# A two-layer expert block: scatters into one table per choice, and a new order of the stage pieces

### Which function is being tuned?

```python
def ffn(x):                                  # T = 2048 tokens
    xn = xf * rsqrt(mean(xf * xf) + eps)
    topk_p, topk_i = top_k(softmax(xn @ router_w.T), 2)
    rw = topk_p / sum(topk_p)
    dispatch = first 320 tokens, in order, that chose the expert
    xg = xf[dispatch]
    eout = (silu(xg @ rg) * (xg @ ru)) @ rd
    routed = zeros.at[dispatch].add(eout * weight)
    return (silu(x @ sg) * (x @ su)) @ sd + routed

x = x + 0.5 * ffn(layernorm(x))
x = x + attn(layernorm(x))                   # 16 heads of 8; the scores are taken over features
x = x + 0.5 * ffn(layernorm(x))
```

### What does the change do?

There is one table of T + 128 rows for each of a token's two choices, one behind the other in DRAM, so that no row is written by two experts. The scatters are plain writes and no longer wait for those of the expert before; `yw` has three buffers in place of two, each with a semaphore of its own. `gathered` works out the row on VectorE (`home`), with one instruction more. `combine` and `finish` load two tables and add both, with one add more per chunk. Twice as many rows are zeroed at the start of a layer. Besides, the order of the pieces on all four engines is new: in the tables below only what stands near the parts named is shown.

```diff
-    (-4, "transpose", 0), (-1, "route", 0), (0, "rank", 0), (3, "transpose", 1), (5, "route", 1), (7, "transpose", 2),
-    (9, "rank", 1), (10, "route", 2), (12, "transpose", 3), (13, "rank", 2), (15, "route", 3), (18, "rank", 3),
+    (-4, "transpose", 0), (-2, "route", 0), (0, "transpose", 1), (2, "rank", 0), (4, "route", 1), (4, "transpose", 2),
+    (6, "rank", 1), (8, "transpose", 3), (13, "route", 2), (15, "rank", 2), (17, "route", 3), (21, "rank", 3),
...
-    (116, "combine", 0), (116, "a_stats", 0), (117, "a_var", 0), (120, "combine", 1), (120, "combine", 2),
-    (120, "a_stats", 1), (120, "a_stats", 2), (122, "a_var", 1), (122, "combine", 3), (124, "a_var", 2),
-    (124, "a_kq", 0), (124, "a_own", 0), (124, "a_exp", 0), (126, "a_norm", 0), (126, "a_kq", 1), (126, "a_own", 1),
...
-    (158, "rank", 7), (158, "place", 7), (251, "finish", 0), (253, "finish", 1), (255, "finish", 2),
-    (258, "finish", 3),
...
+    (117, "combine", 0), (117, "a_stats", 0), (118, "a_var", 0), (120, "combine", 1), (120, "combine", 2),
+    (120, "a_stats", 1), (121, "a_var", 1), (121, "a_stats", 2), (121, "a_kq", 0), (121, "a_var", 2),
+    (121, "a_own", 0), (124, "a_exp", 0), (125, "a_norm", 0), (125, "a_kq", 1), (125, "a_own", 1), (127, "a_exp", 1),
...
+    (130, "combine", 3), (130, "place", 4), (131, "transpose", 5), (133, "a_stats", 3), (133, "a_var", 3),
...
+    (156, "best", 7), (156, "choose", 7), (157, "rank", 7), (157, "place", 7), (252, "finish", 0), (254, "finish", 1),
+    (265, "finish", 2), (269, "finish", 3),
...
-    ("ffn_pow", 0), ("ffn_pow", 1), ("ffn_rms", 0), ("ffn_pow", 2), ("ffn_pow", 3), ("ffn_rms", 1), ("dispatch", 0),
-    ("ffn_rms", 2), ("dispatch", 1), ("ffn_rms", 3), ("dispatch", 2), ("dispatch", 3), ("add_outputs", 0, 0),
+    ("ffn_pow", 0), ("ffn_pow", 1), ("ffn_pow", 2), ("ffn_rms", 0), ("ffn_pow", 3), ("ffn_rms", 1), ("ffn_rms", 2),
+    ("dispatch", 0), ("dispatch", 1), ("ffn_rms", 3), ("dispatch", 2), ("dispatch", 3), ("add_outputs", 0, 0),
...
@@ -121,13 +121,14 @@
     ROW = H + 4
     COL_ID, COL_E0, COL_W1, COL_DW = H, H + 1, H + 2, H + 3
     FAR = 4096
+    TABLE = T + P
     LN_EPS = 1e-5
     RMS_EPS = 1.1920928955078125e-07
     SCALE = float(HEAD) ** -0.5
     HPP = 2
     PIECES = HT // HPP
     PIECE = HPP * 2 * P
-    RAW_RING, XG_RING, H_RING, XA_RING = 4, 6, 3, 3
+    RAW_RING, XG_RING, YW_RING, H_RING, XA_RING = 4, 6, 3, 3, 3
     SHARED, EXPERT = "shared", "expert"
@@ -182,7 +183,7 @@
         rows_dram = [nc.dram_tensor(f"rows_{l}", [E * CAP, ROW], F32, kind="Internal").ap() for l in range(LAYERS)]
-        sums_dram = [nc.dram_tensor(f"sums_{l}", [T + P, H], F32, kind="Internal").ap() for l in range(LAYERS)]
+        sums_dram = [nc.dram_tensor(f"sums_{l}", [TOP * TABLE, H], F32, kind="Internal").ap() for l in range(LAYERS)]
         cst = sb("cst", [P, 3 * P])
         ident, block_mask = cst[:, 0:P], cst[:, P:2 * P]
@@ -215,9 +216,11 @@
         xg = sb("xg", [P, XG_RING, NB, ROW])
         xgT_hi = sb("xgT_hi", [P, 2, CAP], F32R)
         xgT_lo = sb("xgT_lo", [P, 2, CAP], F32R)
+        first = sb("first", [P, NB])
         wsl = sb("wsl", [P, XG_RING, NB])
-        yw = sb("yw", [P, 2, NB, H])
-        sums = sb("sums", [P, 2, TPC, H])
+        home = sb("home", [P, XG_RING, NB], U32)
+        yw = sb("yw", [P, YW_RING, NB, H])
+        sums = sb("sums", [P, 2, TOP, TPC, H])
         stat = sb("stat", [P, LAYERS + 1, TILES, 6])
@@ -289,7 +292,7 @@
         dispatched = [sem(f"dispatched{l}") for l in range(LAYERS)]
         rows_in = [sem(f"rows_in{i}") for i in range(XG_RING)]
         xg_turned, xg_hi_done, xg_lo_done = sem("xg_turned"), sem("xg_hi_done"), sem("xg_lo_done")
-        added = sem("added")
+        scattered = [sem(f"scattered{i}") for i in range(YW_RING)]
         sums_in = [sem(f"sums_in{i}") for i in range(2)]
         combined = sem("combined")
         xa_turned, xaT_done = sem("xa_turned"), sem("xaT_done")
@@ -310,6 +313,9 @@
         def gidx(l, e):
             return l * E + e
+        def scatter_landed(eng, g):
+            eng.wait_ge(scattered[g % YW_RING], 16 * NB * (g // YW_RING + 1))
+
         def raw_ready(eng, p):
             eng.wait_ge(raw_in[p % RAW_RING], 16 * (p // RAW_RING + 1))
@@ -332,10 +338,10 @@
                              init_row[:].unsqueeze(1).to_broadcast([P, E * CAP // P, ROW])).then_inc(rows_init[l], 16)
             def init_sums(l):
-                for c in range(CHUNKS):
-                    sp.dma_start(sums_dram[l][c * C:(c + 1) * C, :].rearrange("(p t) h -> p (t h)", p=P), zeros[:])\
-                        .then_inc(sums_init[l], 16)
-                sp.dma_start(sums_dram[l][T:T + P, :], zeros[:, 0:H]).then_inc(sums_init[l], 16)
+                for k in range(TOP):
+                    for c in range(CHUNKS):
+                        rows = sums_dram[l][k * TABLE + c * C:k * TABLE + (c + 1) * C, :]
+                        sp.dma_start(rows.rearrange("(p t) h -> p (t h)", p=P), zeros[:]).then_inc(sums_init[l], 16)
             load_x(0)
             piece(0)
@@ -367,7 +373,7 @@
                     if e == 0:
                         sp.wait_ge(dispatched[l], 16 * TOP * TILES)
                     if g >= XG_RING:
-                        sp.wait_ge(added, 16 * NB * (g - XG_RING + 1))
+                        scatter_landed(sp, g - XG_RING)
                     full = CAP // P
                     sp.dma_start(xg[:, g % XG_RING, 0:full, :],
                                  rows_dram[l][e * CAP:e * CAP + full * P, :].rearrange("(j p) c -> p j c", p=P))\
@@ -378,14 +384,15 @@
                 if l == 0:
                     init_rows(1)
                     init_sums(1)
-                sp.wait_ge(added, 16 * NB * E * (l + 1))
+                for e in range(E - YW_RING, E):
+                    scatter_landed(sp, gidx(l, e))
                 for c in range(CHUNKS):
                     k = l * CHUNKS + c
                     if k >= 2:
                         sp.wait_ge(combined, k - 1)
-                    sp.dma_start(sums[:, k % 2, :, :],
-                                 sums_dram[l][c * C:(c + 1) * C, :].rearrange("(t p) h -> p t h", p=P))\
-                        .then_inc(sums_in[k % 2], 16)
+                    for j in range(TOP):
+                        rows = sums_dram[l][j * TABLE + c * C:j * TABLE + (c + 1) * C, :]
+                        sp.dma_start(sums[:, k % 2, j], rows.rearrange("(t p) h -> p t h", p=P)).then_inc(sums_in[k % 2], 16)
             for c in range(CHUNKS):
                 sp.wait_ge(combined, CHUNKS + c + 1)
@@ -819,8 +826,10 @@
                 dve.tensor_tensor(xgT_lo[:, g % 2, :], psM[0][:, 0:CAP], xgT_hi[:, g % 2, :].bitcast(F32), ALU.subtract)\
                     .then_inc(xg_lo_done, 1)
-                then(dve.tensor_scalar(wsl[:, r, :], xg[:, r, :, COL_E0], float(e), None, ALU.is_equal))
-                then(dve.tensor_tensor(wsl[:, r, :], wsl[:, r, :], xg[:, r, :, COL_DW], ALU.mult))
+                then(dve.tensor_scalar(first[:], xg[:, r, :, COL_E0], float(e), None, ALU.is_equal))
+                dve.scalar_tensor_tensor(out=home[:, r, :], in0=first[:], scalar=-float(TABLE), in1=xg[:, r, :, COL_ID],
+                                         op0=ALU.mult, op1=ALU.add)
+                then(dve.tensor_tensor(wsl[:, r, :], first[:], xg[:, r, :, COL_DW], ALU.mult))
                 then(dve.tensor_tensor(wsl[:, r, :], wsl[:, r, :], xg[:, r, :, COL_W1], ALU.add))
             def out_add(u):
@@ -835,16 +844,17 @@
                 g = gidx(*units[u][1:])
                 dve.wait_ge(out_turned, experts_before(u + 1))
-                if g >= 2:
-                    dve.wait_ge(added, 16 * NB * (g - 1))
+                if g >= YW_RING:
+                    scatter_landed(dve, g - YW_RING)
                 for j, (r0, n) in enumerate(BLOCKS):
-                    ins = dve.tensor_scalar(yw[0:n, g % 2, j, :], psM[1][0:n, j * P:(j + 1) * P],
+                    ins = dve.tensor_scalar(yw[0:n, g % YW_RING, j, :], psM[1][0:n, j * P:(j + 1) * P],
                                             wsl[0:n, g % XG_RING, j:j + 1], None, ALU.mult)
                 ins.then_inc(out_read, 1)
             def add_sums(k, c):
-                dve.wait_ge(sums_in[k % 2], 16 * (k // 2 + 1))
-                ins = dve.tensor_tensor(X[:, tiles_of(c), :], X[:, tiles_of(c), :], sums[:, k % 2], ALU.add)
+                dve.wait_ge(sums_in[k % 2], 16 * TOP * (k // 2 + 1))
+                then(dve.tensor_tensor(X[:, tiles_of(c), :], X[:, tiles_of(c), :], sums[:, k % 2, 0], ALU.add))
+                ins = dve.tensor_tensor(X[:, tiles_of(c), :], X[:, tiles_of(c), :], sums[:, k % 2, 1], ALU.add)
                 ins.then_inc(combined, 1)
                 dve.wait_ge(combined, k + 1)
@@ -941,10 +951,11 @@
             pool.memset(mhalf[:], -0.5).then_inc(pool_const, 1)
             then(pool.memset(init_row[:], 0.0))
             then(pool.memset(quarter[:], 0.25))
```

(87 more changed lines are left out.)

### What does the profiler show before the change?

One profiled execution on the slowest core, in us unless ns is written; L12 is line 12 of the kernel. 1 busy time (PEld: TensorE's weight loads), 2 busy tenths in 40 slices (PEclk: granted clock), 3 DMA queues, 4 the chain that ended last, 5 costly groups with the idle time before them and its releaser, 6 DMA issues.

```text
span 334.6 us, 5361 instructions
## 1 busy us (share of the span) xinstructions
PE 295.4 (88%) x1774; PEld 256.7 (77%) x1774; DVE 188.3 (56%) x686; ACT 125.2 (37%) x282; POOL 164.1 (49%) x157
## 2 busy tenths in 40 slices
PE   0599979999999999909977999979999999999944
PEld 0489768888888888808856989859889888888844
DVE  3998565368745644227667678635434556554414
ACT  2374335246434333205642444342232443433210
POOL 5558787600653666613121767781700465556620
PEclk9999979999999999987996999999999999999995
DMA  8939425147339223231000101100031133222246
GB/s 222 300 91 342 178 69 150 46 109 201 37 54 303 22 22 29 21 87 50 2 1 0 34 32 35 55 13 1 0 84 41 10 47 42 24 20 20 24 81 188
DMA packets 32235, 25.84 MB, mean 77 GB/s; under 512 B 3601, under 2 KB 27592, under 8 KB 32080
## 3 DMA queue, kind: packets, MB, share of 16 engines
q1 hardware_dynamic: 23984, 19.96, 20.9%
q0 software_dynamic: 7936, 5.34, 11.7%
q10 hardware_dynamic: 288, 0.20, 0.4%
HBM read 14.18 MB, written 12.93 MB: 81 GB/s over the span
## 4 chain that ended last, share of the span: by engine, by line
PE 34%; POOL 23%; DMA 20%; issue 13%; DVE 6%; ACT 2%; POOLq 1%; SPq 0%; DVEq 0%
DMA sums<-yw,xg 15%; POOL sums L997 15%; PE psD L449 8%; POOL rows L983 7%; PE psG L427 3%; PE psG L428 3%; PE psG L429 3%; PE psU L429 3%; PE psU L427 3%; DMA sums<-sums 3%; PE psU L428 3%; PE psM L475 2%; PE psD L452 1%; DMA X<-x 1%; PE psM L527 1%
## 5 line engine op out<-in xcount | busy, mean ns | idle before, releaser
L709 DVE TENSOR_TENSOR Hd<-S,psU 128x512 f32<-128x512 f32 (+1 forms) x128 | 74.7, 584 | 81.7 <-ACT S L616 74.9
L616 ACT ACTIVATE S<-psG 128x512 f32<-128x512 f32 (+1 forms) x128 | 66.1, 516 | 129.2 <-PE psU L429 128.9
L997 POOL DMA_INDIRECT sums<-yw,xg x48 | 72.9, 1519 | 83.9 <-DVE yw L841 39.2
L983 POOL DMA_INDIRECT rows<-XN,place_u x64 | 64.2, 1002 | 30.5 <-issue 17.2
L449 PE MATMUL psD<-wd,Hd 128*128 128x128 f32 x512 | 71.5, 285 | 4.8 <-DVE Hd L709 4.8
L449 PEld LDWEIGHTS psD<-wd,Hd 128*128 128x128 f32 x512 | 69.0, 201 | 8.6 <-DVE Hd L709 5.0
L452 PE MATMUL psD<-Hd,wd 128*128 128x320 f32 x128 | 44.8, 432 | 0.0
L427 PE MATMUL psG<-xT_hi,wgu_hi 128*128 128x512 f32 x64 | 32.7, 511 | 8.5 <-DVE Hd L709 8.5
L427 PE MATMUL psG<-xgT_hi,wgu_hi 128*128 128x320 f32 x64 | 32.1, 502 | 0.0
L957 POOL TENSOR_TENSOR rstd<-var_eps,mhalf 128x4 f32<-128x4 f32 x12 | 13.0, 1081 | 37.5 <-DVE var_eps L730 37.4
L429 PE MATMUL psG<-xT_hi,wgu_lo 128*128 128x512 f32 x64 | 26.2, 409 | 0.0
(11 more groups left out here) (123 smaller groups left out, 469.3 us busy)
## 6 DMA issues: line engine op xcount, KB each, us to landing
raw<-w_gate_up SPq DMA_DIRECT2D x20, 256.0 KB, 3.1
rows<-init_row SPq DMA_DIRECT2D x2, 1320.0 KB, 10.2
xg<-rows SPq DMA_DIRECT2D x16, 132.0 KB, 2.4
wd<-w_down SPq DMA_DIRECT2D x1, 2048.0 KB, 9.9
sums<-zeros SPq DMA_DIRECT2D x8, 256.0 KB, 5.1
sums<-sums SPq DMA_DIRECT2D x8, 256.0 KB, 3.0
X<-x SPq DMA_DIRECT2D x4, 256.0 KB, 4.8
rows<-XN,place_u POOLq DMA_INDIRECT x64, 2.3
```

The source lines that it names most:

```text
L616: act.activation(S[:, n % 2, 0:N], psG[n % 2][:, 0:N], ACT.Silu).then_inc(silu_done, 1)
L709: dve.tensor_tensor(Hd[:, n % H_RING, 0:N], S[:, n % 2, 0:N], psU[n % 2][:, 0:N], ALU.mult)\
L983: pool.indirect_dma_start(out=rows_dram[l], out_offset=bass.IndirectOffsetOnAxis(ap=place_u[:, l, k, c * TPC + t:c * TPC + t + 1], axis=0) ...
L997: pool.indirect_dma_start(out=sums_dram[l], out_offset=bass.IndirectOffsetOnAxis(ap=xg[0:n, g % XG_RING, j, COL_ID:COL_ID + 1].bitcast(U32 ...
```

### What were the times without the change?

| | |
|---|---|
| time, median of 3 runs | 337.44 us (336.42 to 339.32) |
| the profiled execution, span | 334.6 us |
| TensorE busy | 295.4 us (88%) |
| VectorE busy | 188.3 us (56%) |
| ScalarE busy | 125.2 us (37%) |
| GpSimd busy | 164.1 us (49%) |
| share of the chain that ended last: PE, POOL, DMA | 34%, 23%, 20% |
| landing of the scatter-adds within that chain | 15% |

### What was predicted before the run?

TensorE was taken to bound most of the kernel, and the scatter chain where a layer's sums are needed. The sum -9 - 5.5 + 1.5 - 2.5 = -15.5 took 337.4 to about 322 us, range 316 to 329.

### What happened to the run time?

The kernel now needs 3.6% less time.

The kernel after took 326.1 us (median of four executions, 324.1 to 328.6), the one before 338.3 us beside it (336.4 to 339.3); the ratio is 0.964, 95% interval 0.959 to 0.969. A second comparison, made later on another chip with six executions of after, gave 326.2 against 336.6 us, ratio 0.962 (0.958 to 0.966). Ratios leave out executions more than 1.5% above the fastest of the same kernel; medians in this text keep them.

The account below looks back on a forecast made before the run.

Parts of the forecast that it names:

- the second table's cost: Whole kernel: a second add of 0.69 us a chunk, partly on the attention's path, and twice the zeroing and loading; 1.5 us back.
- the change takes the landing out of each step: Scatter chain of both layers: without the landing in each step, the last trio can start about 5 us earlier.
- The 5 us by which the last trio was to start earlier: Both layers: the last expert's three scatters can start about 5 us earlier, the landing being out of each step.
- a landing near 318: End of the kernel: the last scatter should land near 318 and the sums near 321.5.
- The term for the first layer's sums: Wait in `combine`: 7.5 of 8.3 us of idle TensorE go, and 1.5 us more from the clock; 9 us.
- the clock's 1.5 us: First layer's sums: TensorE's clock no longer falls there, worth 1.5 us beside the idle time.
- The term for the end: Last expert to the end: sums come earlier, TensorE's last products then set the end, about 5.5 us earlier.
- the 4 of the forecast: End of the kernel: the sums arrive near 321.5, about 4 us ahead of 325.33.
- The term for the new order: Opening and attention: their new order of pieces was credited with 2.5 us.
- The way named as the strongest to a slower time: Opening or attention: VectorE held at a wait starves TensorE, lowering its clock, for more than 14.5 us; time 342 us.

### Why was the prediction right in time and side, and where its steps missed?

The forecast was 322 us, 316 to 329, faster with a chance of 0.93; measured were 326.1 us, ratio 0.964. The side and the main cause were right; the sum promised 15.5 us and the medians show 12.2. At the two places where the sums are awaited the profiles show 6.6 and 2.9 us for the 9 and 5.5 promised, the second table's cost included, and the new order cost time in the opening. The range, which reaches 7 us above the forecast, held these misses.

**The main cause.** The kernel is faster because a trio of scatters (the three of one expert) now takes less time than TensorE needs for the next expert, so the sums are complete soon after the last expert instead of one backlog later; and because the last trio itself is 2.0 us shorter (6.65 to 4.65 us from its first issue to its landing), at each of the two places where the sums are awaited. Before, a trio of adds followed the one before it after 7.35 to 7.55 us, and an expert took 6.63; the last trio of the first layer began 7.3 us after its data were ready, that of the second 4.9 us. After, it is 0.3 us. With the new scatters in the old order of the pieces the kernel took 328.3 us against 337.2 (ratio 0.975), and its profile was 6.6 us shorter from the last shared slot ahead of the first layer's sums to the first expert of the second layer, and 2.6 us at the end. With the new order and the old scatters it took 339.3 us, with single times from 334.2 to 341.4, so that no gain of the order alone is shown.

**The step "the change takes the landing out of each step".** The effect was right, the reason too narrow. With plain writes that still wait for the landing of the expert before, the kernel took 324.1 us, ratio 0.956 (0.948 to 0.965), not slower than without the wait. With adds into the two tables that don't wait, it took 332.3 us, ratio 0.985: there was no backlog there either, but the last trio took 6.8 us. So dropping the wait is one way to a sufficient rate, and the plain write is another that does it by itself and shortens the last trio too: 0.96 us an issue for 1.56, and 2.1 us a landing for 3.0. What the two tables bring is that no two experts write the same row, so that a plain write loses nothing. The 5 us by which the last trio was to start earlier about fit: measured from the moment its data are ready it is 7.0 us in the first layer and 4.6 in the second. But a landing near 318 is the data's 310.61 and a trio of adds, 6.7 us, behind them; that the trio would be 2.0 us shorter was left out.

On why the adds stood in turn at all: the Trainium skill, "DMA: Bandwidth & Descriptors", section "Rules for kernel authors", says that an accumulating DMA reads its destination and writes it later, and that another write landing in between is lost, so the earlier one's semaphore has to be waited for. No run here took the wait from adds into one table. The same page of the Trainium skill, section "Anatomy of one DMA — SWDGE (gpsimd) path", gives such a DMA a fixed cost of about 2.0 us, most of it completion; the plain scatter's landing of 2.1 us here agrees with that, the add's 3.0 us lies above it.

**The term for the first layer's sums, 9 us, was too large.** It was 7.5 us of TensorE's idle time and 1.5 us for the clock. From slot 57, the last before the sums are waited for, to slot 88, the first expert of the second layer, the profile shows 115.4 us before and 105.9 after, 9.5 less, but this stretch also holds the attention in its new order. The scatters alone, in the old order, made it 6.6 us less (108.8): TensorE idled 10.3 us for 15.3, and the same matmuls took 98.6 us for 100.1. So the clock's 1.5 us came as forecast, and the idle time went down by 5.1 us and not by 7.5. The second table's cost is within these 5.1. Its share was not measured; the forecast had put 1.5 us for it over the whole kernel.

**The term for the end, 5.5 us, failed as sized.** The profile shows 2.9 (17.4 to 14.5 from slot 125 to the end). The step said that TensorE's last products would set the end. They don't; VectorE does. Its timeline after:

```profile
314.67 0.69 DVE L856 TENSOR_TENSOR X<-X,sums 128x512 f32<-128x512 f32 x1 [1.66 <-DMA sums<-sums]
...
320.46 0.69 DVE L839 SCALAR_TENSOR_TENSOR X<-psD,X 128x512 f32<-128x512 f32 x1 [1.25 <-PE psD L456]
321.19 0.69 DVE L856 TENSOR_TENSOR X<-X,sums 128x512 f32<-128x512 f32 x1
321.91 0.69 DVE L857 TENSOR_TENSOR X<-X,sums 128x512 f32<-128x512 f32 x1
322.64 0.69 DVE L856 TENSOR_TENSOR X<-X,sums 128x512 f32<-128x512 f32 x1
323.36 0.69 DVE L857 TENSOR_TENSOR X<-X,sums 128x512 f32<-128x512 f32 x1
```

The sums come earlier than forecast: VectorE's first add starts 9.0 us after the last expert's output is ready (305.71 to 314.67), where it was 14.7 (310.61 to 325.33), 5.8 us less for the 4 of the forecast. TensorE's last product follows: it ends 8.1 us after the hidden product of slot 125 starts, where it was 13.3, so the 5.5 us are nearly there. But it ends at 320.4, and behind it stand five operations of VectorE, 3.6 us from 320.46 to 324.05: the last output and both adds of the last two chunks, which the new order puts there as `finish` at half slots 265 and 269. Before, the last product ended at 330.6, and the last add, begun just ahead of that, and the output ran to 331.84, 1.3 us behind it:

```profile
330.42 0.69 DVE L847 TENSOR_TENSOR X<-X,sums 128x512 f32<-128x512 f32 x1 [0.90 <-DMA sums<-sums]
331.15 0.69 DVE L830 SCALAR_TENSOR_TENSOR X<-psD,X 128x512 f32<-128x512 f32 x1
```

So 2.3 us of the 5.2 by which the last product came earlier were lost again. Two of the five operations, 1.4 us, are adds of the second table; a third is the first add of a chunk that before was added ahead of the last product. The old order of `finish` is no better: with it and the new scatters the end took 14.8 us, 14.5 after.

**The term for the new order, 2.5 us credited, was wrong for the opening.** There the new order cost time. It makes TensorE wait 3.08 us for the second piece of the split weights, and it puts `place` of the first chunk behind two hidden products, so that GpSimd's 32 dispatches, about 1.27 us apart, begin later. GpSimd's timeline, before and then after:

```profile
20.92 1.20 POOL L983 DMA_INDIRECT rows<-XN,place_u  x1 [2.12 <-DVE place_u L811]
```

```profile
23.24 1.17 POOL L994 DMA_INDIRECT rows<-XN,place_u  x1 [4.46 <-DVE place_u L818]
```

Across the five profiles with the new opening slot 57 came 1.2 to 4.5 us later than in the kernel before; in the two with the old opening, 0.1 and 0.3. The size goes with TensorE's clock around the 3.08 us wait: in two profiles it stayed at 2.4 GHz (a 512-column matmul 0.40 us), and slot 57 was 1.2 to 1.6 us late; in three it fell to 1.2 GHz (0.63 us), and it was 3.8 to 4.5. In two of these three the clock had also first risen later, and the wait ended 1.2 and 1.5 us later than in the best one. No run held the clock and changed nothing else, so that the clock makes the whole of the difference is not shown. With the old opening and all else of the change the kernel took 325.0 us, with the new one 326.2 beside it; the intervals of their ratios overlap, so that the opening costs time in the median is argued from the profiles and not shown by the timing. In the attention the order did gain: with the new scatters the stretch from slot 57 to 88 took 108.8 us in the old order and 104.6 to 106.7 in the new one, 2.1 to 4.2 us less, about what was credited to the whole order.

**What was luck.** The way named as the strongest to a slower time, a starved TensorE with a lowered clock in the opening, did happen, at up to 4.5 us instead of the 14.5 it would have needed. The stretches above add up to the 7.8 us between the two profiled executions. Of the other 4.4 us of the medians, 1.9 are that before was profiled in its fastest execution and 2.5 that after was in its slowest; in which stretch they lie no trace shows. The 2.5 us credited to the new order stood without a working of its own; that the attention gained about as much is luck.

### What carries over to other kernels?

Compare the rate of a serial side chain with the rate at which the main engine feeds it: a chain 12% too slow (7.42 us a step against 6.63) over eight experts was worth 4.9 us at the next barrier, and 7.3 us where one late landing came on top. Anything that brings it under the feeding rate, a dropped wait or a cheaper transfer, takes away the whole backlog, and the cheaper transfer shortens the last step as well, 2.0 us here. Then count what stands behind the last product on the engine that finishes: five operations of 0.7 us were on the path there, and part of the gain went into them. After a wait of some 3 us TensorE was at its lower clock in three of five profiles and not in the other two, so judge an order of pieces that leaves it such a wait by several executions.

### What did the runs show of the hardware that was not expected?

- An indirect scatter of the same rows costs GpSimd 0.96 us as a plain write and 1.56 us as an add, and lands in 2.1 against 3.0 us. It is the add itself and not the table: with two tables and adds the issue was 1.56 and the landing 3.06 us. For the same 5.34 MB the queue has 3584 packets with plain writes and 7936 with adds, in one table or in two.
- In the kernels with the new opening the same wait of 3.08 us, within the stretch from 18 to 23 us, was followed by matmuls at the higher clock in two of five profiles (0.40 us, granted clock 1.00) and at the lower one in three (0.63 us, 0.55 to 0.83 over 20 to 30 us). The Trainium skill, "TensorE: Matmul & The Clock Gate", section "What's actually happening", says that the moment at which the clock changes differs from run to run. These traces agree: in the same five profiles the first matmul of 512 columns that took 0.40 us or less began between 17.07 and 19.51 us.
- While the next layer's tables were being zeroed, at about 100 us, single scatter landings took much longer than the 3.0 and 2.1 us seen otherwise: 5.6 us for the third add of one trio before (102.39 to 108.00), and with plain writes in turn the next trio could begin only at 105.91, 5.1 us after the issue at 100.77. In the kernel after one took 6.8 us, and nothing waited for it. That the zeroing is the cause was not tested.
